# A layer's prologue in another order: token tiles and the query weights first, the context values under the queries, the output weights in the first step

### Which function is being tuned?

```python
def _L0_xattn_ref(q, k, v, Wq, bq, Wk, bk, Wv, bv, Wo, bo):   # q = layernorm(x), k = v = context
    qp = q @ Wq + bq
    kp = k @ Wk + bk
    vp = v @ Wv + bv
    ...
    attn = jnp.einsum('bhqd,bhkd->bhqk', qh, kh) * scale      # 16 heads of 32
    attn = jax.nn.softmax(attn, axis=-1)
    out = jnp.einsum('bhqk,bhkd->bhqd', attn, vh)
    ...
    return out @ Wo + bo
...
x = x + _L0_xattn_ref(_layernorm(x, axis=-1), ctx_1024, ctx_1024, ...)
x = x + _L0_ffn_ref(_layernorm(x, axis=-1), ...)
x = x + _L1_xattn_ref(...)        # as above, with a mask
x = x + _L1_ffn_ref(...)
```

### Which lines change?

The first four token tiles are loaded ahead of everything in the first layer, tiles 2 and 3 into memory of their own (`x_ahead`), and the query weights after them; in the second layer the query weights are loaded already when the last expert tiles have been transposed. In the first layer the step t = -1 begins with the tokens, then come the query weights' parts and the keys, and the context values and their spreading stand between the four query products. In the second layer the query weights' parts and the keys stay ahead of the tokens, and the values' split and spreading come under the queries. The low parts of the weights move from POOL to DVE. Wo is split inside step t = 0. `sel` and `v_one` lie in the memory of `pT`, `stage_o` and `x_ahead` in that of `oT`. PSUM of the keys and of the spreading is `pA` in place of `pW`.

```diff
-        split.at = after_xT - 2 * KD * ST * P
+        split.at = 31552
         sel = split.take(GK)
...
+            def first_tiles(l):
+
+                x_d = io["x"] if l == 0 else x2_d
+                for j in range(2):
+                    sp.dma_start(x_in[:, j, :], x_d[j * P:(j + 1) * P, :]).then_inc(x_loaded[j], 16)
+                for j in range(2):
+                    sp.dma_start(x_ahead[:, j, :], x_d[(2 + j) * P:(3 + j) * P, :]).then_inc(ahead_loaded[j], 16)
...
+                if l == 0:
+                    first_tiles(l)
+                    load_query_weights(l)
+                    for i in range(2 * KD + 3):
+                        load_context(l, i)
+                    load_output_weights(l)
+                    return
+                sp.wait_ge(S["tx_ready"], SLOT_TILES * l)
+                load_query_weights(l)
+                sp.wait_ge(S["y_added"], SLOT_TILES * l)
+                for i in range(XB):
+                    sp.wait_ge(part_stored[i], 16 * all_turns(i, SLOT_TILES * l))
+                first_tiles(l)
+                load_output_weights(l)
...
         @block.tensor
...
             def attention(l):
                 pe.wait_ge(S["const_ready"], 1)
-                pe.wait_ge(S["k_lo"], GROUPS * HPG * (l + 1))
-                pe.wait_ge(S["v_lo"], BATCH * NCH * (l + 1))
-                pe.wait_ge(S["wo_lo"], l + 1)
-                pe.wait_ge(S["bias_loaded"], 48 * (l + 1))
+                if l == 1:
+                    keys(l)
+                    context_values(l)
...
+                            if isinstance(t, int) and t == 0:
+                                pe.wait_ge(S["k_lo"], GROUPS * HPG * (l + 1))
+                                pe.wait_ge(S["k_zero"], l + 1)
+                                pe.wait_ge(S["v_lo"], BATCH * NCH * (l + 1))
...
+                    if start and l == 0:
+                        keys(l)
                     for h in range(2):
                         for u in range(2):
...
                             if x:
                                 queries(j)
+                            if start and l == 0 and j == 1:
+                                context_values(l)
+                            if start and l == 0 and j == 2:
+                                spread(l, 0)
+                                spread(l, 1)
+                            if start and l == 0 and j == 3:
+                                spread(l, 2)
+                                spread(l, 3)
+                                spread(l, 4)
+                                spread(l, 5)
+                            if start and l == 1 and j < 3:
+                                spread(l, 2 * j)
+                                spread(l, 2 * j + 1)
...
         @block.scalar
...
+                    if start and l == 1:
+                        query_weights(l)
+                        keys(l)
                     if start:
                         norm(0, 0)
...
+                        if isinstance(t, int) and t == 0 and j == 2:
+                            output_weights(l)
+                    if start and l == 0:
+                        query_weights(l)
+                        keys(l)
...
         @block.vector
...
+            def query_weights(l):
+                dve.wait_ge(S["wq_hi"], l + 1)
+                dve.tensor_tensor(wq[1], stage_q, f32(wq[0]), ALU.subtract).then_inc(S["wq_lo"], 1)
+
+            def output_weights(l):
+                dve.wait_ge(S["wo_hi"], l + 1)
+                dve.tensor_tensor(wo[1], stage_o, f32(wo[0]), ALU.subtract).then_inc(S["wo_lo"], 1)
...
                     start = isinstance(t, int) and t < 0
+                    if start and l == 1:
+                        keys(l)
                     if start:
                         norm(0, 0)
...
+                    if isinstance(t, int) and t == 0:
+                        output_weights(l)
+                    if start and l == 0:
+                        query_weights(l)
+                        keys(l)
+                    if start and l == 1:
+                        context_values(l)
...
         @block.gpsimd
...
-                for w, part, stage in (("wq", wq, stage_q), ("wo", wo, stage_o)):
-                    pool.wait_ge(S[w + "_hi"], l + 1)
-                    pool.tensor_tensor(part[1], stage, f32(part[0]), ALU.subtract).then_inc(S[w + "_lo"], 1)
```

More of the change, by code:

```diff
@@ L118, in build @@
         raw_19264 = sb("raw_19264", [P, 8192])
-        sb("raw_27456", [P, 4096])
+        raw_27456 = Arena(sb("raw_27456", [P, 4096]))
         raw_31552 = sb("raw_31552", [P, 4096])
@@ L166, in build @@
         mask_t = plain.take(2, KEYS)
-        plain.at = 2 * D
+        plain.at = 4 * D
+        stage_q = plain.take(KD, D)
         k_one = plain.take(GROUPS, BATCH, KEYS)
-        plain.at = 2 * D
         vtmp = plain.take(BATCH, D)[0:KEYS]
-        stage_q = plain.take(KD, D)
-        stage_o = plain.take(KD, D)
+        assert plain.at <= after_prob
         plain.at = after_prob
+        x_ahead = raw_27456.take(2, D)
+        stage_o = raw_27456.take(KD, D)
         wk = plain.take(KD, D)
@@ L250, in build @@
         pW = [ctx.enter_context(nc.psum_tensor(f"pW{i}", [P, 512], F32)) for i in range(4)]
-        for s in ("const_a", "const_ready", "sel_set", "sel_made", "wk_loaded", "wv_loaded", "wq_loaded", "wo_loaded", "bias_loaded", "wq_hi", "wq_lo", "wo_hi",
+        for s in ("const_a", "const_ready", "sel_set", "sel_made", "wk_loaded", "wv_loaded", "wq_loaded", "wo_loaded", "bq_loaded", "bias_loaded", "wq_hi", "wq_lo", "wo_hi",
                   "wo_lo", "k_zero", "k_low_zero", "k_ready", "k_scaled", "k_hi", "k_lo", "v_ready", "v_biased", "v_hi", "v_split", "v_spread", "v_lo",
@@ L264, in build @@
         x_loaded = [sem(f"x_loaded{i}") for i in range(2)]
+        ahead_loaded = [sem(f"ahead_loaded{i}") for i in range(2)]
         res_loaded = [sem(f"res_loaded{i}") for i in range(2)]
@@ L316, in opening, with ahead, x_tile @@
             return isinstance(s, int) and s == 0 and j < 2
+        def ahead(s, j):
+            return isinstance(s, int) and s == 0 and j >= 2
+        def x_tile(s, j):
+            return x_ahead[:, j % 2, :] if ahead(s, j) else x_in[:, j % 2, :]
         def row_before(t, row):
@@ L397, in load_context, with load_query_weights, load_output_weights @@
                     sp.dma_start(bv_b, io[p + "bv"].partition_broadcast(KEYS)).then_inc(S["wv_loaded"], 16)
[L399 to L403, removed]
+            def first_tiles(l):
[4 more added lines that the diff above has]
+                    sp.dma_start(x_ahead[:, j, :], x_d[(2 + j) * P:(3 + j) * P, :]).then_inc(ahead_loaded[j], 16)
+            def load_query_weights(l):
                 p = f"L{l}_"
                 sp.dma_start(stage_q, io[p + "wq"]).then_inc(S["wq_loaded"], 16)
-                sp.dma_start(bq_c[:, :], io[p + "bq"]).then_inc(S["bias_loaded"], 16)
+                sp.dma_start(bq_c[:, :], io[p + "bq"]).then_inc(S["bq_loaded"], 16)
+            def load_output_weights(l):
+                p = f"L{l}_"
                 sp.dma_start(stage_o, io[p + "wo"]).then_inc(S["wo_loaded"], 16)
@@ L409, in prepare @@
                 sp.dma_start(gate[:, :, :], io[p + "gate"]).then_inc(S["bias_loaded"], 16)
+            def prepare(l):
+                if l == 0:
[12 more added lines that the diff above has]
+                load_output_weights(l)
             def fill_padding(e, rows):
@@ L424, in step @@
                     if isinstance(t, int) and t == 0:
-                        sp.wait_ge(S["v_lo"], BATCH * NCH * (l + 1))
-                        sp.wait_ge(S["wo_lo"], l + 1)
+                        sp.wait_ge(S["v_biased"], BATCH * (l + 1))
                     def load(s, j):
                         m = 4 * s + j
-                        if not opening(s, j):
-                            sp.wait_ge(S["xn_ready"], m - 1 + TILES * l)
+                        sp.wait_ge(S["xn_ready"], m - (3 if isinstance(s, int) and s == 1 and j < 2 else 1) + TILES * l)
                         sp.dma_start(x_in[:, j % 2, :], x_d[bass.ds(m * P, P), :]).then_inc(x_loaded[j % 2], 16)
@@ L450, in step @@
                     if x:
[L451 to L455, removed]
+                        if not (isinstance(t, int) and t < 0):
+                            load(t + 1, 2)
+                            load(t + 1, 3)
                     if masked:
@@ L548, in experts @@
                 slot_loop(sp, step, True)
-            for i in range(2 * KD + 3):
-                load_context(0, i)
             for l in range(LAYERS):
@@ L563, in _, with keys @@
         def _(pe):
-            def prepare(l):
+            def keys(l):
                 pe.wait_ge(S["wk_loaded"], 16 * (KD + 2) * (l + 1))
@@ L570, in prepare, with context_values @@
                     for k in range(KD):
-                        mm = pe.matmul(pW[g][:, 0:BATCH * KEYS], wk[:, k, g * P:(g + 1) * P],
```

(91 more changed lines are left out.)

1 line of the change is left out of this document (removed).

### What did one profiled run look like?

How to read it: one execution, slowest core, us unless ns; L and a number is a source line. 1 busy time by engine, 2 the same in 40 slices (tenths; PEclk the granted TensorE clock), 3 DMA queues, 4 the chain that set the end, 5 groups by cost and what they waited for, 6 DMA issues and landing times. The chain is left out here.

```text
span 1661.8 us, 32445 instructions
## 1 busy us (share of the span) xinstructions
PE 1418.6 (85%) x8880; PEld 1248.9 (75%) x8881; DVE 1136.9 (68%) x2360; ACT 757.7 (46%) x1804; POOL 687.7 (41%) x838
## 2 busy tenths in 40 slices
PE   4589898899986699999965789989999976899996
PEld 2478787788876599999944678878878865888785
DVE  6577777877776665555574687787778665766565
ACT  2344345444434433333323675676666564333332
POOL 4234535644654522222241244474365335433233
PEclk8789999999997699999987899999999977999998
DMA  4211423331354767867631103133123136797785
GB/s 133 77 33 52 147 70 114 122 129 58 128 187 162 237 205 239 262 195 219 206 121 48 35 28 106 53 105 130 44 96 128 61 146 211 245 278 238 243 248 164
DMA packets 105027, 236.86 MB, mean 143 GB/s; under 512 B 20269, under 2 KB 20397, under 8 KB 104016
## 3 DMA queue, kind: packets, MB, share of 16 engines
q1 hardware_dynamic: 77840, 150.67, 30.4%
q0 software_dynamic: 27072, 84.77, 13.5%
HBM read 150.70 MB, written 100.56 MB: 151 GB/s over the span
## 5 line engine op out<-in xcount | busy, mean ns | idle before, releaser
L784 PEld LDWEIGHTS pA<-split 128*128 128x128 f32 x1872 | 245.4, 193 | 47.7 <-issue 38.2
L784 PE MATMUL pA<-split 128*128 x1872 | 256.6, 287 | 24.0 <-DVE split L1469 19.6
L1469 DVE TENSOR_TENSOR split<-pA,split 128x512 fp32r<-128x512 f32 x156 | 107.5, 690 | 141.2 <-ACT split L1047 141.2
L667 PE MATMUL pW<-split 128*128 128x512 f32 x768 | 201.5, 415 | 2.8 <-DVE split L1206 2.8
L809 PE MATMUL pW<-split 128*128 x702 | 201.1, 413 | 1.0 <-DVE split L1483 1.0
L628 PE MATMUL pW<-split 128*128 128x512 f32 x768 | 192.0, 400 | 11.2 <-DVE split L1232 11.2
L1643 POOL TENSOR_TENSOR plain<-plain,rden 128x1232 f32<-128x1232 f32 x64 | 144.2, 2252 | 79.5 <-DVE rden L1186 79.0
L628 PEld LDWEIGHTS pW<-split 128*128 128x128 f32 x768 | 144.6, 193 | 40.7 <-DVE split L1232 13.0
L667 PEld LDWEIGHTS pW<-split 128*128 128x128 f32 x768 | 148.9, 200 | 33.4 <-DVE split L1206 3.6
L1611 POOL TENSOR_SCALAR veps<-mv 128x1 f32<-128x1 f32 x128 | 30.8, 241 | 345.2 <-DVE mv L1150 286.6
L1222 DVE TENSOR_TENSOR split<-pA,split 103x512 fp32r<-103x512 f32 (+1 forms) x192 | 120.4, 683 | 52.9 <-ACT split L918 52.9
(11 more groups left out here) (160 smaller groups left out, 2493.6 us busy)
## 6 DMA issues: line engine op xcount, KB each, us to landing
plain<-first_slots SPq DMA_DIRECT2D x78, 264.0 KB
plain<-half_results SPq DMA_DIRECT2D x78, 260.0 KB
plain<-first_slots SPq DMA_DIRECT2D x78, 256.0 KB, 3.4
plain<-second_slots SPq DMA_DIRECT2D x78, 256.0 KB, 3.4
plain<-x SPq DMA_DIRECT2D x64, 256.0 KB, 2.9
plain<-x_after_layer SPq DMA_DIRECT2D x64, 256.0 KB, 3.0
raw<-L_up SPq DMA_DIRECT2D x16, 512.0 KB, 7.6
first_slots<-x SPq DMA_DIRECT2D x8, 520.0 KB, 5.8
```

The source lines that it names most:

```text
L667: mm = pe.matmul(bank[:, :], wq[a][:, k, m * P:(m + 1) * P], xT[b][:, k, :], start=(k == 0 and i == 0), stop=(k == KD - 1 and i == 2))
L784: mm = pe.matmul(bank, xgT[u % 2][a][:, k, :], w_up[l][b][:, bass.ds(e * (KD * HID) + k * HID, HID)], start=(k == 0 and i == 0), stop=(k = ...
L1469: dve.tensor_tensor(xgT[u % 2][1], pA[:, u % 2, :].rearrange("p (k n) -> p k n", k=KD), f32(xgT[u % 2][0]), ALU.subtract).then_inc(S["xg_l ...
```

### How fast was the old version?

| | |
|---|---|
| time, median of 3 runs | 1658.61 us (1657.01 to 1661.84) |
| the profiled execution: its time, its span | 1663.57 us, 1661.8 us |
| PE, DVE, ACT, POOL busy | 85%, 68%, 46%, 41% of the span |
| keys on PE (L571), first layer | 6.29 us from 9.51 us |
| keys on PE (L571), second layer | 4.44 us from 844.73 us |
| context values on PE (L578), each layer | 7.03 us |
| low parts of the keys on DVE (L1110), first and second layer | 13.91 us and 5.60 us, 16 instructions each |
| low parts of Wq and Wo on POOL (L1600), first and second layer | 9.04 us and 9.28 us |
| high parts of Wq and Wo on ACT (L858), each layer | 3.71 us |
| last add of the first layer's experts (L1498) begins | 843.83 us |
| granted TensorE clock in 41.5 to 57.7 us, in 57.7 to 71.3 us | 0.50, 0.88 of full speed |

### What did the forecast say?

The prediction took a chain over engines, not TensorE's peak, to set the end where the change acts. It summed 1658.6 - 16 (first layer) - 15 (second layer) + 5 (Wo's split) = 1633 us, range 1625 to 1643.

### Faster or slower?

New time over old: 0.9871, so faster.

The kernel with the change takes 1638.16 us (median of 4 runs, 1632.82 to 1639.98) beside 1657.87 us (median of 4 runs) for the kernel before: 19.7 us less. The ratio over the runs of both is 0.9871, with a 95% interval of 0.9846 to 0.9895, that is 17 to 26 us less. The profiled execution of after took 1638.75 us (span 1636.9 us), close to its median. The profiled execution of before (1663.57 us) is 5.7 us above its own median, so the difference of the two traces, 24.9 us of span, is some 5 us too large. Where it matters the stretches are compared one by one.

What follows compares the result with a forecast made beforehand.

Steps and rivals of the forecast that it cites:

- First layer, forecast 16 us less: First layer's prologue: tokens start at about 7 us, queries from about 27 us, scores at about 55.5 us, 16 us less.
- Second layer, forecast 15 us less: Second layer's prologue: statistics earlier, some spreading back under the queries, scores at about 892 us, 15 us less.
- about 857.5 us, 18 us earlier: Second layer: start of token statistics, without GpSimd's split and with value work moved behind the tokens, 18 us earlier.
- 3.5 us for the value work behind the statistics: Second layer: about 3.5 us of spreading comes back under the queries.
- The split taken off GpSimd: Second layer: GpSimd's split runs beside two VectorE copies stretched to 4 and 5 us; removing it helps statistics start earlier.
- The output weights' split in step 0, forecast 5 us given back: Step 0: VectorE gets Wo's low part, an estimated 2.3 us a layer, ScalarE its high part; 5 us in both layers.
- The way to the other side: Both prologues: VectorE's in-order queue and crowded transfers eat the gains, Wo's 5 us stay: 1664 us; chance of slower 0.03.

### Why was the prediction right, and where its terms were off?

**The main cause.** The kernel is 19.7 us faster mainly because the first layer normalises and transposes its first four token tiles while the weights are still landing. That chain takes 16 us in which every engine is busy for 4.7 to 6.2 us only, since each tile passes VectorE, GpSimd, ScalarE, TensorE and back. Before, it began at 41.49 us, behind the key and value work; after, at 6.78 us. With the keys and the query weights' parts put ahead of the tokens again in the first layer alone, and all else as changed, the kernel took 1658.19 us beside 1658.27 us for the kernel before, and the first scores, the start of the pipeline's first full step, began at 74.0 us instead of 54.6. Some 4 us of these 19.4 come from the transfers, which in that kernel still bring the tokens first, so that the keys' weights landed 4.4 us later than before; the estimate for the order of the engines' work alone is 15 us.

**First layer, forecast 16 us less: right.** Forecast were tokens from 7 us, queries from 27 us and scores at 55.5 us; measured 6.8, 27.2 and 54.6. The lead is 17.45 us. It is half of the 34.7 us by which the tokens start sooner, because keys, weight parts, context values and their spreading over the heads now stand behind the tokens; TensorE is busy 24.8 of the 27.4 us from the first query product to the scores.

**Second layer, forecast 15 us less: the term that missed.** Measured from the keys to the scores it is 7.9 us less (54.6 against 62.5). The step that failed is the start of the first token statistics at "about 857.5 us, 18 us earlier": they came 13.0 us earlier. The forecast began VectorE's key work right behind the last add of the experts, as before. But the change also turned the order of two things on VectorE: the copy of 128 x 16 region bases, which waits for GpSimd's token numbers and so for the experts' last stores, now stands ahead of the key work. The memset of the low keys began 7.8 us behind the last add instead of 1.2. With the key work put back ahead of that copy the statistics came 12.9 us behind the keys, as forecast, and the scores 49.45 us instead of 54.58, and the kernel took 1633.0 us instead of 1638.2. The rest of the miss is 2 us: the forecast gave back 3.5 us for the value work behind the statistics, and it was 5.1, and it rounded 18 less 3.5 up to 15.

**The split taken off GpSimd: right in kind.** In the kernel before, a cast and a subtraction of VectorE in the second layer were stretched by it (the forecast took both for copies), and two of the 16 small key subtractions in the first, which it did not count (13.91 us for the 16 in place of 5.44). With that part of the change alone, on the kernel before, the time fell by 5.3 us (ratio 0.9956, 0.9931 to 0.998), and the scores came 3.1 and 3.6 us sooner. In the kernel before, the longest of the 16 subtractions took 4601 ns and the median one 309. The 77x512 cast took 4033 ns against 424: it began at 858.71 us, behind a subtraction of GpSimd that had begun at 857.82 us and took 4.6 us, and ended at 862.7 us, 0.3 us after it. The Trainium skill, in SBUF — State Buffer, section Who interferes with whom, calls the pair of ports that VectorE and GpSimd share an exclusive lock: the later of the two is blocked for the whole instruction. The trace agrees.

**The output weights' split in step 0, forecast 5 us given back: right within the noise.** The low part of the output weights (Wo) now stands in the softmax of the pipeline's first step, in the queue of VectorE, and takes 2.28 us there in each layer; in the first layer VectorE has no idle time around it, in the second it also waits 1.0 us for ScalarE's high part. With that operation done three times instead of once, 9.2 us of VectorE work more in both layers, the kernel took 9.5 us longer by the medians and 5.6 us by the traces; nothing was taken back by the later steps. One such operation in each layer is then 3 to 5 us.

**The sum.** 17.45 + 7.9 less 3 to 5 is 20 to 22 us, and 19.7 was measured (17 to 26 by the interval); the forecast had 16 + 15 - 5 = 26. Its 1633 us is 5 us short of the 1638.2 measured: 7 us too much for the second layer, 1.5 us too little for the first. That the two misses have opposite signs is luck, and the range of 1625 to 1643 us was wide enough for what was left.

**The way to the other side** was that VectorE's queue and crowded transfers eat the gain. The queue did so in part: the 5 us of the second layer were lost in it, though to a small copy that waits, and not to the load of keys, weights, queries and spreads. The transfers cost nothing that shows: they run at 308 GB/s under the tokens, and the keys' weights, behind tokens and Wq, had landed by 13.9 us (in the kernel with the keys first, which uses them at once), 4.4 us later than before. In the changed kernel TensorE comes to the keys at 21.3 us and does not wait.

### What carries over to other kernels?

A chain that passes four engines and keeps each of them a third busy belongs under the transfers and under work that fills an engine, not behind them: moving it was worth 15 to 19 us in one layer. Value work put between the queries is not free: in the first layer, with the keys ahead of the tokens, it lengthened the stretch from queries to scores by 15 us and so took back the 13 us that its removal from the front had given. When a prologue is taken apart, look at each engine's queue for the small instruction that happens to be first now, and at whom it waits for: a copy of 16 columns cost 5 us. Work deferred from the prologue into a later step is not hidden if it goes to the very engine that bounds that step.

### What did the runs show of the hardware?

Two operations of VectorE beside a memset of GpSimd fared differently. The copy of 128x16, which takes 0.17 us alone, took 2.02 us from 834.37 us of the changed kernel and ended with GpSimd's memset (834.21 to 836.36); in the first layer it took 2.31 us from 4.44 us, with GpSimd's memsets running from 4.28 to 6.71 us. The subtraction of 128x2048, with two inputs, took 2.28 us in the kernel with the key work first, though it began at 835.40 us, in the middle of GpSimd's memset (834.81 to 836.96), and no longer than the 2.29 us in the changed kernel with GpSimd idle. SBUF — State Buffer of the Trainium skill, in SBUF: two separate sides, says that an operation of VectorE with two inputs in SBUF contends only with a GpSimd operation that reads SBUF. These two durations agree with it.

The granted clock did not tell how fast TensorE ran after a start from idle. In the changed kernel the record shows 1.00 (2.4 GHz) from 6.8 to 27.2 us, yet the four transposes of a token tile took 1.09 to 1.12 us there, as in the kernel before (1.12 us, where 0.50, 1.2 GHz, was recorded), and 0.66 us at 64.88 us; the keys took 6.16 us against 4.44 us in the second layer. What the engine's real rate was there is open.
